# Convolution: GpSimd's first low part of a frame waits for VectorE's first product of the next frame

## The edit

In steps where a further frame is prepared, GpSimd's first low part of frame w (rows 0 to 127) waits, beyond the high part, until VectorE's first product of frame w + 1 is complete. The order of the instructions on each engine stays as it is.

```diff
             def low(w, k, c):
                 rows = slice(0, ROWS[c])
                 pool.wait_ge(high_done, 2 * w + c + 1)
+                if 2 <= w < STEPS - 1 and c == 0:
+
+                    pool.wait_ge(tap_done, 2 * (w + 1) + 1)
                 pool.tensor_tensor(g_l[rows, k, c, :], full[rows, k, c, :], g_h[rows, k, c, :].bitcast(F32),
                                    ALU.subtract).then_inc(low_done, 1)
```

## The computation

```python
x = jnp.swapaxes(top_feat.reshape(b * n, t, c), 1, 2)
y = lax.conv_general_dilated(x, conv_w, window_strides=(1,), padding='VALID',
                             dimension_numbers=('NCH', 'OIH', 'NCH'), feature_group_count=c)   # 7 taps
y = y + conv_b[None, :, None]
y = jnp.swapaxes(y, 1, 2)
mu = jnp.mean(y, axis=-1, keepdims=True)
var = jnp.mean(jnp.square(y - mu), axis=-1, keepdims=True)
ln = (y - mu) * lax.rsqrt(var + LN_EPS) * ln_gamma + ln_beta
act = jnp.where(ln >= 0, ln, NEG_SLOPE * ln)
out = jnp.mean(act, axis=1)
```

## Where the time went without the edit

| | |
|---|---|
| time, median of 3 runs | 5500.44 us (5495.53 to 5500.95) |
| profiled execution, its own time | 5499.97 us |
| its span | 5498.2 us |
| granted TensorE clock, mean | 0.963 of full speed |
| busy over the span | PE 89%, PEld 66%, DVE 82%, ACT 66%, POOL 45% |
| busy tenths in the last 16 of 40 slices | DVE 7999999999999998, POOL 3448898989898987 |
| page, `low` (L1344 POOL) | x416, 710.1 us busy, 1707 ns each |
| page, first and second product (L1483 DVE) | x416, 574.3 us busy, 1381 ns each |
| page, GpSimd's sums (L1354 POOL) | x800, 1147.2 us busy, 213.0 us idle before them, released by ACT p_bent L1419 |

### One profiled run, no edit

One profiled execution on the slowest core, in us unless ns is written; L12 is line 12 of the kernel. 1 busy time (PEld: TensorE's weight loads), 2 busy tenths in 40 slices (PEclk: granted clock), 3 DMA queues, 4 the chain that ended last, 5 costly groups with the idle time before them and its releaser, 6 DMA issues. The chain is left out here.

```text
span 5498.2 us, 75548 instructions
## 1 busy us (share of the span) xinstructions
PE 4866.1 (89%) x23936; PEld 3653.1 (66%) x23936; DVE 4503.7 (82%) x7803; ACT 3602.5 (66%) x7666; POOL 2448.2 (45%) x1540
## 2 busy tenths in 40 slices
PE   7999899999999996776777779989898989898987
PEld 6888788888888885555555545555555655565655
DVE  4333588888888885677776789999999999999998
ACT  3333577777777774223232248888888888888887
POOL 1000000000000002344333448898989898989897
PEclk9999999999999998888888889999999999999999
DMA  5665433333333332232322234444444444444443
GB/s 191 208 212 194 134 93 93 92 89 86 88 93 93 92 89 84 88 115 97 112 94 92 79 118 133 146 140 147 137 149 140 146 140 146 137 152 137 149 137 122
DMA packets 471612, 684.72 MB, mean 125 GB/s; under 512 B 99889, under 2 KB 230961, under 8 KB 471218
## 3 DMA queue, kind: packets, MB, share of 16 engines
q1 hardware_dynamic: 471218, 679.89, 39.8%
HBM read 478.43 MB, written 201.33 MB: 124 GB/s over the span
## 5 line engine op out<-in xcount | busy, mean ns | idle before, releaser
L1615 PE MATMUL p_bank<-p_g_h,p_win 128*128 128x512 f32 (+1 forms) x3328 | 1419.8, 427 | 96.3 <-DVE p_total L1525 84.0
L1615 PE MATMUL p_bank<-p_g_l,p_win 128*128 128x512 f32 (+1 forms) x3328 | 1318.6, 396 | 0.0
L1354 POOL TENSOR_TENSOR p_total<-p_total,p_bent 128x512 f32<-128x512 f32 x800 | 1147.2, 1444 | 213.0 <-ACT p_bent L1419 213.0
L1615 PEld LDWEIGHTS p_bank<-p_g_h,p_win 128*128 128x128 f32 (+1 forms) x3328 | 631.8, 190 | 462.3 <-issue 278.3
L605 DVE TENSOR_REDUCE p_nmax<-p_score 128x1 f32<-128x1024 f32 x512 | 627.2, 1225 | 165.7 <-PE p_score L484 165.6
L1344 POOL TENSOR_TENSOR p_g_l<-p_full,p_g_h 128x512 fp32r<-128x512 f32 (+1 forms) x416 | 710.1, 1707 | 89.6 <-ACT p_g_h L1386 77.1
L572 ACT ACTIVATE p_e_h<-p_turned 128x512 fp32r<-128x512 f32 x1024 | 556.6, 597 | 291.0 <-PE p_turned L496 290.8
L1615 PEld LDWEIGHTS p_bank<-p_g_l,p_win 128*128 128x128 f32 (+1 forms) x3328 | 634.6, 191 | 100.4
L855 POOL MEMSET p_ident<- 128x128 f32 x1 | 0.2, 205 | 1525.4 <-POOLq L362 1525.4
L612 DVE TENSOR_TENSOR p_e_l<-p_turned,p_e_h 128x512 fp32r<-128x512 f32 x1024 | 655.9, 682 | 10.7 <-ACT p_e_h L572 2.1
L562 ACT ACTIVATE p_expd<-p_score,p_nmax 128x1024 f32<-128x1024 f32 x512 | 574.1, 1121 | 11.0 <-DVE p_nmax L605 11.0
(11 more groups left out here) (196 smaller groups left out, 8480.5 us busy)
## 6 DMA issues: line engine op xcount, KB each, us to landing
p_win<-chosen SPq DMA_DIRECT2D x416, 256.0 KB, 2.8
p_win<-chosen SPq DMA_DIRECT2D x416, 192.0 KB, 3.1
p_f_win<-feat_rows SPq DMA_DIRECT2D x208, 256.0 KB, 3.7
p_f_win<-feat_rows SPq DMA_DIRECT2D x208, 192.0 KB, 4.1
p_x_tok<-in_x SPq DMA_DIRECT2D x16, 2048.0 KB, 10.9
qk_hi<-p_qk_out SPq DMA_DIRECT2D x64, 512.0 KB, 2.7
qk_lo<-p_qk_out SPq DMA_DIRECT2D x64, 512.0 KB, 3.6
v_split<-p_v_out SPq DMA_DIRECT2D x64, 512.0 KB, 3.2
```

The costliest lines, as they stand in the source:

```text
L1354: pool.tensor_tensor(row, row, bent[:, g, j - 1, :], ALU.add).then_inc(pool_added, 1)
L1615: ins = pe.matmul(bank[:, g, j, :], win[rows, v % 2, c, t * P:(t + 1) * P], gg[rows, v % 2, c, :], start=c == 0 and part == 0, stop=c == 1 ...
```

## On the chip

Change in run time: +1.4%.

The changed kernel took 5576.69 us (median of 4 runs, 5572.27 to 5581.24) against 5500.24 us before: a ratio of 1.0142, 95% interval 1.013 to 1.0154. It is 76 us slower. TensorE's granted clock is the same (0.964 against 0.963), and the phases ahead of the convolution take the same time: the first products of the convolution start at 3215 us and 3219 us. From the first to the last first product (3214.91 to 5523.40 us, before 3218.51 to 5449.53 us) the convolution takes 77.5 us more. The span of the profiled execution is 5572.5 us.

The account below looks back on a forecast made before the run. The prediction put the limit in the convolution, with VectorE busy above nine tenths and its products on the chain of waits. 5500 - 54 - 8 + 14 = 5452 us, stated as 5455, between 5415 and 5520.

Parts of the forecast that it names:

- The product waits for the low part as a whole: Convolution, VectorE's first-tap product: it waits for GpSimd's low part to end, then works; 1.72 to 1.73 us against 0.68.
- Savings of 1.05 us on VectorE, the low part at 1.28 us: Convolution frame: product going first saves about 1.05 us on VectorE; GpSimd's low part takes 1.28 us alone instead of 1.69.
- I keep 0.4 us a frame: About 136 ordinary convolution frames: of the 1.05 us saved, 0.4 us a frame survives, 54 us in all.
- GpSimd has room in ordinary frames: Ordinary convolution frames: GpSimd can end its low part some 0.8 us later, given 213 us of waiting for p_bent.
- The first frames of an image gain 8 us: Convolution, the eight first frames of an image: about 1 us gained each, 8 us in all.
- Frames in which GpSimd also finishes an image cost 14 us: 56 convolution frames without GpSimd idle time: a hand-over gap of about 0.25 us each, 14 us lost.
- The way to slower: Ordinary frames: shifted GpSimd additions delay mean and centred product, net 0.6 us over 136 frames, about 5580 us; slower 0.20.

## Looking back

### Why the prediction was wrong

**The main cause.** The kernel is 76 us slower because in ordinary frames, those in which GpSimd finishes no image, two of GpSimd's sums now run over VectorE's mean and first centred product, and these two lose more than the product ahead of the low part gains. In such a frame the product ahead of the low part gained 1.11 us (1.79 to 0.68). The mean lost 0.55 us (0.16 to 0.71), the first centred product 1.04 us (0.75 to 1.79) and the second product 0.18 us (1.01 to 1.19): a net loss of 0.66 us, and the frame grew from 10.40 to 11.03 us. Cutting the one sum that meets the centred product to 16 of its 512 columns, with the change kept, took 128 us off (5576.7 to 5448.8 us); the same cut without the change took 3 us off (5500.2 to 5497.5 us).

**How the two meetings hang together.** Holding the low part back pushes the first of the two sums later: it starts 0.60 us ahead of the mean instead of 1.84 us, and the mean ends only with it, 0.55 us late. The second sum is not pushed: it starts 0.80 us behind the mean's start in both kernels, when ScalarE's tile is there. Before, the centred product was issued 0.53 us ahead of it. The mean's 0.55 us use that up. In 134 of 136 such frames of the changed kernel the mean's duration and the lead of the centred product over the sum add up to 0.69 or 0.70 us, as before the change (0.16 and 0.53). This is read from the timeline; no run took the first sum away by itself.

**The product waits for the low part as a whole: right.** The forecast read 1.73 us against 0.68 us as standing still until GpSimd's operation ends. With the low part behind it the product took 0.68 us in the ordinary frames. Halving a GpSimd sum's columns shortened it by 0.54 us and the VectorE operation caught by it by 0.56 us. The Trainium skill, "SBUF — State Buffer", section "Who interferes with whom", says that a VectorE instruction with two SBUF inputs contends with a GpSimd instruction that reads SBUF, through an exclusive lock, and that the order of issue decides who blocks. The traces agree: a sum that starts 0.01 to 0.03 us ahead of the centred product holds it for 1.8 us in all, and one that starts 0.53 us behind it leaves it at 0.75 us.

**Savings of 1.05 us on VectorE, the low part at 1.28 us: right.** They measured 1.11 us and 1.30 us.

**"I keep 0.4 us a frame" in ordinary frames: this step failed.** Of the 1.05 us saved on the product the forecast kept 0.4 us as the frame's gain (54 us over 136 frames); the frame lost 0.63 us. The prediction named what could undo it, "later products and means meet GpSimd's additions at new places", and left it as a discount on the gain instead of placing the operations. What decides is a margin of tenths. Before, the second sum was issued 0.53 us behind the centred product. After, in the frame at 4042 us, ScalarE hands the bent tile over at 4043.08, the centred product is issued at 4043.17, and the sum goes first, by 0.01 us, and holds it for its full 1.28 us. In 19 frames of the changed kernel the order falls the other way: 16 are near the start of an image, and three lie in the midst of one. Those three take 10.1 us each, as this frame from 4650.74 to 4660.81 us:

```profile
4657.86 0.46 DVE L1493 TENSOR_SCALAR p_tap_mean<-p_tap_sum 128x2 f32<-128x2 f32 x1
4658.44 0.75 DVE L1500 SCALAR_TENSOR_TENSOR p_full<-p_tapped,p_tap_mean,p_sign 128x512 f32<-128x512 f32 x1
...
4658.66 1.67 POOL L1357 TENSOR_TENSOR p_total<-p_total,p_bent 128x512 f32<-128x512 f32 x1 [0.37 <-ACT p_bent L1422]
```

Here the mean took only 0.46 us, so VectorE is 0.22 us ahead and takes 0.75 us; GpSimd is the one that waits, and the frame is 10.07 us. In the second of the three the mean took 0.64 us; in the third it took its usual 0.72 us and the sum came 0.17 us later. What made these differ wasn't settled.

**GpSimd has room in ordinary frames: right, and beside the point.** The waits of GpSimd for p_bent were real (213 us) and it never became the engine that sets the frame. But its idle time was also the time in which VectorE ran undisturbed. After the change GpSimd idles 2.89 us ahead of the low part, and its remaining work lies closer together over VectorE's.

**The first frames of an image gain 8 us: right in size.** The three frames at the start of each of the seven later images got shorter by 0.7 to 1.15 us together, 7.2 us in all.

**Frames in which GpSimd also finishes an image cost 14 us: right in kind.** They cost 10.2 us, 0.18 us a frame where 0.25 us was forecast. The forecast laid it to a gap at the hand-over, and GpSimd's idle time in one such frame did go from 0.08 to 0.78 us. The saving failed to come there too: the first product stays at 1.78 us, since it meets the sum ahead of the low part.

**The way to slower: it is what happened.** The prediction gave the shifted additions on the mean and the centred product as the strongest way to the other side, with 0.6 us a frame and 5580 us; 0.63 us and 5577 us were measured. Of the two additions that it called shifted, only the one on the mean moved; the other met the centred product because that came later. This way had a chance of 0.20, and the range ended at 5520 us, below it. A mechanism with a definite time, decided by an order that two rows of the timeline could bound, should have had the range reach it.

**TensorE waiting for the late low parts: a rival that looked good in the profile and was not the cause.** From 3400 to 5400 us its weight loads waited 145 us for them and its matmuls 67 us. With the second low part handed over sooner these waits were gone, and the kernel still took 5577.5 us: TensorE then stood as long for VectorE's sums and in waits without a named releaser.

**Why moving the sum away gained so little.** With the sum held until the first centred product was written, the change measured 5498.0 us, level with before. The product's 1.11 us are matched by longer times of the mean (0.54), the second product (0.29) and the second centred product (0.38), 1.21 us together. The ordinary frame still came out 0.07 us shorter (10.33 us), which these durations don't explain. Making one operation go first moved its wait to others, since GpSimd's work still fell where VectorE needed the ports.

### What to carry to other kernels

Where two engines shut each other out for whole instructions, a wait that frees one instruction can just move the other engine's load onto the next ones; count the sum over every instruction that can be caught, a frame later too, before calling any of it a gain. Write down, for each of them, the margin between its issue and that of the other engine's next operation, and take off it what the operations ahead of it may lose: here 0.53 us of margin less 0.55 us of a delayed mean left nothing, and cost 1.04 us. An engine's idle time is worth something to its partner, even if that engine is on nobody's path.

### What the runs showed of the hardware

In these traces the turn goes to the one who waits, not to the one who comes again. When a GpSimd operation ends with a VectorE operation waiting, VectorE gets in ahead of GpSimd's next one, which then stands for it: a sum of 1.28 us shows 1.73 us (in the changed kernel from 4038.81 to 4040.53 us, behind the second product). The other way round, before the change the low part, waiting behind the second centred product, got in ahead of the product that VectorE issued next (in the frame at 4009 us the low part took 1.69 us, the product 1.79 us). A caught product of 512 columns, 0.68 us alone, ends 0.55 us after the GpSimd operation in its way; that held for each of the 196 first products before the change from 3340 us on (0.54 to 0.55 us).

A VectorE operation on 2 columns a row with a single SBUF input, the mean, is caught in the same way: 0.16 us alone, 0.71 us in mean while a sum runs, and it ends within 0.1 us of that sum's end. The Trainium skill, "SBUF — State Buffer", section "Who interferes with whom", counts `tensor_scalar` among the operations that can contend with GpSimd, when their operands let them enter a mode that uses the shared ports; the trace agrees, as the 0.71 us show.

A GpSimd addition of 128 x 512 takes 1.28 us, of 128 x 256 0.74 us and of 128 x 16 0.22 us.
